# Token-and-value stage: the values summed on TensorE from diagonal matrices, and the scan moved to the end of the iteration

## Chip, cores and metric

One core of one Trainium2 chip runs the program. The metric is the device time of one execution in microseconds; of several runs the median is given.

## The reference, cut to what matters

32 batches of 500 rows with 128 features pass through a small tower. The change touches the first stage alone, which computes h from the token tables, adds a gated scan to it, and routes each row to two of 64 experts:

```python
g = layer_norm(emb_table[gene], gamma_g, beta_g)                  # gathered rows
v = layer_norm(w_val[None] * value[..., None] + b_val[None], gamma_v, beta_v)
h = g + v
x = layernorm(h)
gates, cands = sigmoid(x @ Wg.T + bg), tanh(x @ Wc.T + bc)
h = h + scan(h_t = (1 - gates) * h_(t-1) + gates * cands)         # along the 500 rows
x = layernorm(h)
top_scores, top_idx = top_k(sigmoid(x @ gate_w.T), 2)             # of 64 experts
pos = rank of each (row, choice) among those of its expert        # 256 slots each
...                                                               # experts, attention, last layer
```

The layer norm of a value row has a closed form. With w and b centred and multiplied by gamma_v, and r the reciprocal root of the row's variance, it is w * (value * r) + b * r + beta. The kernel has w and b as `w_cv` and `b_cv`, value * r as `v_scale`, r as `v_rstd`, and the sum of both betas as `beta`.

## The kernel before

`front` is the first stage. A batch is four chunks (C) of 125 rows (T) on the partitions; a tile of a batch is 125 x 4 x 128. The stage is a software pipeline written out by hand: `pipeline` calls each engine's `body` for iterations 1 to 39, and `it(k)` in it is the batch that lies k iterations back, so one iteration works on up to ten batches at different points of their way. Each engine runs the steps of its `body` in the order written, and semaphores alone tie the engines together. A batch goes this way (k is the lag):

- k = -1 and 0: GpSimd gathers the embedding rows with four indirect DMAs (`gather`, L273); VectorE takes their statistics (L531), folded at k = 1 (L537).
- k = 1: ScalarE scales the values (`scale_values`, L358 and L359): four activations of `w_cv` into `vn` and four of `b_cv` into `bn`.
- k = 2: ScalarE normalizes g into `gn` (L347); GpSimd multiplies it by gamma (`scale_by_gamma`, L280) and adds beta to `vn` (`add_beta`, L285); VectorE adds `bn` to `vn` (`sum_values`, L544) and then `gn` and `vn` into h (`sum_h`, L549).
- k = 3 and 4: statistics of h, normalization into `xn` (L347), transposes on TensorE (`transpose_x`, L465), copy by ScalarE (`copy_xt`, L342), products of the gates (`gate_products`, L494 and L495), sigmoid and tanh (`gates`, L323 and L324).
- k = 5: VectorE makes the inflow (`flow`, L554) and scans (`scan_gates`, L561), TensorE turns the scan back (`transpose_scan`, L428), VectorE adds it to h (`add_scan`, L567) and takes statistics again.
- k = 6: normalization into `x3`, transposes (`transpose_x3`, L457), copy (`copy_x3t`, L336), logits (`logits`, L486).
- k = 7: VectorE takes the top two (L574, L582), turns the experts into numbers, one-hot rows and a mask (L588, L596, L601); TensorE counts ranks by products with triangles and ones (`rank`, and after the reading `count_rest`, both L432); VectorE reads and sums them (L606, L612) and marks five of eight slot rows (`mark_slots`, L620).
- k = 8: ScalarE marks the other three (`mark_rest`, L375 and L381) and tags rows (`tag_row`, L367), GpSimd tags tiles (`tag_tile`, L293), TensorE adds the batch to the map of slots (`place`, L476).

All norms of one iteration share one root: VectorE writes `spread` (L644), GpSimd raises it to the power -0.5 (`root`, L297), VectorE makes `shift` (L653), and ScalarE uses these in the next iteration.

The order within an iteration is, on VectorE: flow and scan (5), statistics of h (3), folds, addition of the scan (5), its statistics, `spread`, top two (7), statistics of g (0), `shift`, route (7), `sum_values` and `sum_h` (2), read and sum ranks, mark slots (7). On ScalarE: three norms, `copy_xt` (4), `tag_row` (8), `copy_x3t` (6), `mark_rest` (8), `scale_values` (1), `gates` (4), `scores` (7). On TensorE: `transpose_x` (4), `transpose_scan` (5), `transpose_x3` (6), `gate_products` (4), `place` (8), `rank` (7), `logits` (6), `count_rest` (7). On GpSimd: two gathers (-1), a wait for the scan of batch (5), gamma and beta (2), `tag_tile` (8), `root`, two gathers (-1). SP stores rows and transposed rows of batch (6).

PSUM has eight banks: two for transposes, two for the products of the gates, one for the scan turned back, one for logits, one for the ranks, one for the map of slots, which is summed over all batches.

`setup` runs ahead of the pipeline. Its GpSimd part writes constants between the gathers of batch 0 and those of batches 1 and 2, which come last on this engine; its VectorE part makes `w_cv`, `b_cv`, `beta`, `v_rstd` and `v_scale`.

## Time and profile before

| | us |
|---|---|
| median of 3 runs | 1704.94 (1703.94 to 1705.29) |
| profiled execution, its own time | 1703.34 |
| span of its instructions | 1701.60 |
| VectorE busy | 1384.3 (81%) |
| TensorE busy | 1350.1 (79%) |
| ScalarE busy | 1207.2 (71%) |
| GpSimd busy | 1101.6 (65%) |
| mean granted TensorE clock | 0.904 of full |

The first stage's pipeline takes the stretch from about 29 us to 494 us; experts and attention follow. "Busy" is the time in which an engine runs an instruction; an instruction's row gives its start, its length and, in brackets, how long the engine sat idle before it and whose signal ended that. Where two instructions follow each other, the start of the next can lie before the end of the last, since they overlap in the pipe: the distance from start to start is what one costs. A matmul in f32 has two records for a product, a transpose one.

### The profile page before, as it was taken

What the parts mean: (1) busy time and instruction counts of PE and PEld (TensorE: products, weight loads), DVE (VectorE), ACT (ScalarE), POOL (GpSimd) and SP (SyncE); (2) the same over time, 40 slices, a digit from 0 to 9 for tenths busy, and PEclk for the clock granted to TensorE, in tenths of its full rate; (3) what the DMA queues carried; (4) which work ended last, traced back from release to release, by engine and by line L of the source; (5) the groups of instructions that cost most, each with busy time, mean ns of one, the idle gap of its engine ahead of it and who ended that gap; (6) DMA issues with size and microseconds to landing.
All of it is one profiled execution on the core that took longest, in us unless ns stands there. A gap on an engine that the chain in (4) does not pass through costs nothing.

```text
span 1701.6 us, 25422 instructions
## 1 busy us (share of the span) xinstructions
PE 1350.1 (79%) x7435; PEld 683.7 (40%) x7435; DVE 1384.3 (81%) x3549; ACT 1207.2 (71%) x2630; POOL 1101.6 (65%) x959
## 2 busy tenths in 40 slices
PE   0356766666559996048999999999999999999996
PEld 0244444444336664023444444444444444444442
DVE  4599999999845555148999999999999999999882
ACT  2689999999734442016878787878787878787876
POOL 6888888886237774876567676666666676765111
PEclk9878777887869998557999999999999999999998
DMA  2122212221126773146374747464646465555430
GB/s 53 35 59 60 66 55 59 60 66 46 49 77 181 190 202 110 29 60 79 53 91 60 86 64 89 62 81 66 84 61 77 63 80 61 74 66 71 60 49 19
DMA packets 175126, 125.65 MB, mean 74 GB/s; under 512 B 53713, under 2 KB 169020, under 8 KB 174988
## 3 DMA queue, kind: packets, MB, share of 16 engines
q1 hardware_dynamic: 140172, 98.67, 35.2%
q0 software_dynamic: 34816, 25.35, 7.5%
q8 instruction: 61, 1.00, 0.3%
q14 instruction: 77, 0.63, 0.1%
HBM read 48.90 MB, written 32.96 MB: 48 GB/s over the span
## 4 chain that ended last, share of the span: by engine, by line
PE 28%; DVE 21%; issue 6%; POOL 3%; DMA 1%; SPq 1%; ACT 0%; POOLq 0%; ACTq 0%
DVE top L1499 12%; PE max_ps L1341 8%; PE s_ps L1354 8%; PE o_ps L1372 8%; DVE h L1517 4%; PE misc L1330 2%; POOL y_pairs L1184 2%; PE misc L1322 1%; DVE top_parts L1507 1%; DVE o L1546 1%; DMA q_st<-top_rows 1%; SPq L1255 1%; DVE c_stats L1525 1%; DVE o_inv L1541 1%; DVE c_mom L1532 1%
## 5 line engine op out<-in xcount | busy, mean ns | idle before, releaser
L1417 ACT ACTIVATE p<-s_ps 125x500 f32<-125x500 f32 x1024 | 553.2, 590 | 163.5 <-PE s_ps L1354 154.4
L1499 DVE TENSOR_REDUCE top<-max_ps 125x2 f32<-125x1000 f32 x512 | 599.4, 1189 | 60.1 <-PE max_ps L1341 54.7
L1341 PE MATMUL max_ps<-k_st,q_st 96*125 96x500 bf16 x1024 | 391.7, 386 | 28.0 <-DVE top L1499 14.4
L1354 PE MATMUL s_ps<-q_st,k_st 98*125 98x500 bf16 x1024 | 402.0, 394 | 9.4 <-DMA q_st<-top_rows 5.4
L1184 POOL DMA_INDIRECT y_pairs<-y_slots,slots_i x256 | 328.4, 1283 | 72.0 <-issue 72.0
L1372 PE MATMUL o_ps<-p,v 125*17 125x500 f32 x2048 | 264.0, 588 | 0.3
L1354 PEld LDWEIGHTS s_ps<-q_st,k_st 98*125 98x125 bf16 x1024 | 138.1, 135 | 294.8 <-ACT p L1417 201.7
L1341 PEld LDWEIGHTS max_ps<-k_st,q_st 96*125 96x125 bf16 x1024 | 141.7, 139 | 102.1 <-DVE top L1499 46.6
L1194 POOL TENSOR_TENSOR c_rstd<-c_var,minus_half 125x4 f32<-125x4 f32 x64 | 66.0, 1031 | 162.7 <-DVE c_var L1536 161.8
L273 POOL DMA_INDIRECT g<-in_L_tok_emb_table,ids_t x116 | 149.3, 1287 | 32.9 <-issue 32.0
L925 POOL DMA_INDIRECT xs<-x_rows,who x128 | 120.9, 944 | 48.5 <-issue 37.8
L1436 ACT ACTIVATE x<-h,c_shift,c_rstd 125x128 f32<-125x128 f32 x128 | 56.2, 498 | 62.7 <-DVE c_shift L1586 62.7
L1517 DVE SCALAR_TENSOR_TENSOR h<-y_pairs,top_scores,h 125x128 f32<-125x128 f32 x128 | 75.0, 628 | 17.1 <-DMA y_pairs<-y_slots,slots_i 17.1
L465 PE MATMUL a_bank<-ident,xn 125*128 125x125 f32 x128 | 25.9, 337 | 77.0 <-ACT xn L347 77.0
L297 POOL TENSOR_TENSOR rstd<-spread,half_down 125x12 f32<-125x12 f32 (+2 forms) x36 | 75.3, 2092 | 14.4 <-DVE spread L644 11.2
L1029 DVE TENSOR_TENSOR s_hid<-s_sig,b_bank 128x500 f32<-128x500 f32 x32 | 21.6, 675 | 69.8 <-ACT s_sig L1008 68.1
L1525 DVE BATCH_NORM_STATS2 c_stats<-h 125x6 f32<-125x128 f32 x256 | 60.4, 279 | 21.8 <-POOL h L1213 19.1
L1372 PEld LDWEIGHTS o_ps<-p,v 125*17 125x17 f32 x2048 | 34.3, 95 | 96.2 <-issue 94.5
L432 PE MATMUL a_bank<-mask,ones 125*125 125x192 bf16 (+2 forms) x192 | 28.0, 260 | 54.5 <-DVE mask L601 42.5
L1219 POOL TENSOR_TENSOR h<-h,o 125x512 f32<-125x512 f32 x32 | 40.4, 1263 | 47.2 <-DVE o L1546 47.0
L1330 PE MATMUL misc<-x_t,w_t 128*128 128x500 f32 x128 | 67.7, 610 | 2.1 <-DVE rest L1553 1.5
L280 POOL TENSOR_TENSOR gn<-gn,gamma_g 125x512 f32<-125x512 f32 x32 | 40.7, 1271 | 41.6 <-DVE scan L561 41.4
(186 smaller groups left out, 2709.7 us busy)
## 6 DMA issues: line engine op xcount, KB each, us to landing
q_st<-q_parts SPq DMA_DIRECT2D x192, 125.0 KB
k_st<-k_parts SPq DMA_DIRECT2D x192, 125.0 KB, 7.5
y_slots<-y SPq DMA_DIRECT2D x32, 256.0 KB
x_rows<-x SPq DMA_DIRECT2D x32, 250.0 KB
x_t<-x_t SPq DMA_DIRECT2D x32, 250.0 KB, 2.5
xt<-x_t SPq DMA_DIRECT2D x32, 250.0 KB
out_h<-res SPq DMA_DIRECT2D x32, 250.0 KB
w<-in_L_ffn_w SPq DMA_DIRECT2D x96, 64.0 KB
```

Source lines behind the costliest of these rows:

```text
L273: pool.indirect_dma_start(out=g[:, s.q4, c, :], out_offset=None, in_=io["L0_tok_emb_table"], in_offset=bass.IndirectOffsetOnAxis(ap=ids_t[ ...
L297: pool.tensor_tensor(rstd[:, now.q2, norms, :], spread[:, norms, :], half_down[:, norms, :], ALU.pow).then_inc(rstd_ready, 1)
L925: pool.indirect_dma_start(out=xs[:, s.q4, u, :], out_offset=None, in_=dram["x_rows"], in_offset=bass.IndirectOffsetOnAxis(ap=keep["who"][: ...
L1184: pool.indirect_dma_start(out=y[:, s.q2, j, :], out_offset=None, in_=dram["y_slots"], in_offset=bass.IndirectOffsetOnAxis(ap=slots_i[:, ti ...
L1330: pe.matmul(misc[:, :L], w_t[:, 3 + a, :], x4_t[:, s.q4 ^ a, :], start=True, stop=True).then_inc((q_ready, k_ready)[a], 1)
L1341: last = pe.matmul(max_ps[:T, t % 2, k, :L], q_st[:NROW, s.q4, head, c * T:(c + 1) * T], k_st[:NROW, s.q4 ^ 1, head, :], start=True, stop= ...
L1354: pe.matmul(s_ps[:T, k, :L], k_st[:, s.q4 ^ 1, head, c * T:(c + 1) * T], q_st[:, s.q4, head, :], start=True, stop=True).then_inc(products, 1)
L1372: last = pe.matmul(o_ps[32 * j:32 * j + DH + 1, :L], v[:, s.q4 ^ 1, c, head, :], p[:, unit % 2, j, k, :], start=c == 0, stop=c == 3, skip_ ...
L1417: act.activation(p[:, t // 4 % 2, t % 4, k, :], s_ps[:T, k, :L], ACT.Exp, scale=float(D) ** -0.5).then_inc(exps, 1)
L1499: dve.tensor_reduce(top[:, t // 8, t // 2 % 4, t % 2 * 2:t % 2 * 2 + 2], max_ps[:T, t % 2, :, :L], axis=AX.X, op=ALU.max, negate=True).the ...
L1517: last = dve.scalar_tensor_tensor(out=here, in0=y[:, s.q2, 2 * c, :], scalar=share[:, bass.ds(tile(s) + c, 1), 0:1], in1=here, op0=ALU.mul ...
L1525: taken = n.done(dve.bn_stats(c_stats[:, norm, c, :], h[:, bass.ds(tile(s) + c, 1), :]))
```

## The change

- Values: `vn` and `bn` go. ScalarE scales the identity instead, by `v_scale` into `w_diag` and by `v_rstd` into `b_diag`, diagonal matrices of 125 columns. TensorE multiplies them with `w_cv` and `b_cv` into one PSUM bank (`value_ps`), two f32 products for each chunk, in a new step `sum_values` at k = 2, first in its order. `b_cv` and `b_diag` have a 126th partition, with beta in the one and ones in the other, so that beta is added by the second product. GpSimd's `add_beta` and VectorE's `sum_values` go; `sum_h` reads the values from PSUM.
- Banks: the map of slots moves into columns 256 to 511 of the ranks' bank, which one product with zeros opens for both.
- Order on VectorE: flow and scan move from the head of the iteration, at k = 5, to its end, at k = 4, between the mask and the reading of the ranks; `sum_h` moves between the statistics of g and `shift`.
- Order on ScalarE: `gates` ahead of `scale_values`. On TensorE: `transpose_scan` (now k = 4) after `rank`, then `count_rest`, then `logits`.
- GpSimd waits for the marks of batch (8) in place of the scan of batch (5).
- Setup: GpSimd fills `b_diag` with ones and a longer `no_mask` with zeros; SP moves the row of beta to the 126th partition after VectorE has made it.

```diff
@@ -139,7 +139,7 @@
         w_cv = sb("w_cv", [T, C, D])
-        b_cv = sb("b_cv", [T, C, D])
+        b_cv = sb("b_cv", [T + 1, C, D])
         gamma_g = sb("gamma_g", [T, D])
@@ -161,8 +161,8 @@
         gn = sb("gn", [T, 2, C, D])
-        vn = sb("vn", [T, 2, C, D])
-        bn = sb("bn", [T, 2, C, D])
+        w_diag = sb("w_diag", [T, 2, C, T])
+        b_diag = sb("b_diag", [T + 1, 2, C, T])
         stats = sb("stats", [T, 3, C, 6])
@@ -189,8 +189,8 @@
         rank_e = sb("rank_e", [T, C, 2, E])
-        no_mask = sb("no_mask", [T, C * E], BF16)
-        xt_ps, gate_ps, cand_ps, scan_ps, x3t_ps, logit_ps, rank_ps, where_ps = banks
+        no_mask = sb("no_mask", [T, 512], BF16)
+        xt_ps, gate_ps, cand_ps, scan_ps, x3t_ps, logit_ps, rank_ps, value_ps = banks
 
@@ -198,7 +198,7 @@
         gamma_done = sem("gamma_done")
-        beta_added = sem("beta_added")
+        values_ready = sem("values_ready")
         row_tagged = sem("row_tagged")
@@ -280,11 +280,6 @@
 
-            def add_beta(s):
-                pool.wait_ge(values_scaled, s.b + 1)
-                pool.tensor_tensor(vn[:, s.q2, :, :], vn[:, s.q2, :, :], bc(beta[:, :], 1, C, [T, C, D]),
-                                   ALU.add).then_inc(beta_added, 1)
-
             def tag_tile(s):
@@ -300,11 +295,10 @@
                     gather(s, 0, 2)
-                if s := it(5):
-                    pool.wait_ge(scanned, s.b + 1)
+                if s := it(8):
+                    pool.wait_ge(at_ready, s.b + 1)
                 if s := it(2):
                     scale_by_gamma(s)
-                    add_beta(s)
                 if s := it(8):
@@ -353,10 +347,10 @@
                 if s.after(2):
-                    act.wait_ge(h_summed, s.b - 1)
-                for c in range(C):
-                    act.activation(vn[:, s.q2, c, :], w_cv[:, c, :], ACT.Copy, scale=v_scale[:, s.tile() + c:s.tile() + c + 1])
-                    last = act.activation(bn[:, s.q2, c, :], b_cv[:, c, :], ACT.Copy,
+                    act.wait_ge(values_ready, s.b - 1)
+                for c in range(C):
+                    act.activation(w_diag[:, s.q2, c, :], ident[:T, :T], ACT.Copy, scale=v_scale[:, s.tile() + c:s.tile() + c + 1])
+                    last = act.activation(b_diag[:T, s.q2, c, :], ident[:T, :T], ACT.Copy,
                                           scale=v_rstd[:, s.tile() + c:s.tile() + c + 1])
@@ -405,20 +399,30 @@
                     mark_rest(s)
+                if s := it(4):
+                    gates(s)
                 if s := it(1):
                     scale_values(s)
-                if s := it(4):
-                    gates(s)
                 if s := it(7):
...
             act.wait_ge(placed, B)
-            act.copy(where[:, :], where_ps[:, :CAP]).then_inc(where_copied, 1)
+            act.copy(where[:, :], rank_ps[:, CAP:]).then_inc(where_copied, 1)
 
...
         def _(pe):
-            pe.matmul(rank_ps[:T, :C * E], ones[:, :], no_mask[:, :], start=True, stop=False, skip_group_check=True)
+            pe.matmul(rank_ps[:, :], no_mask[:, :128], no_mask[:, :], start=True, stop=False, skip_group_check=True)
+
+            def sum_values(s):
+
+                pe.wait_ge(values_scaled, s.b + 1)
+                if s.after(1):
+                    pe.wait_ge(h_summed, s.b)
+                for c in range(C):
+                    pe.matmul(value_ps[:T, c * D:(c + 1) * D], w_diag[:, s.q2, c, :], w_cv[:, c, :], start=True, stop=False)
+                    last = pe.matmul(value_ps[:T, c * D:(c + 1) * D], b_diag[:, s.q2, c, :], b_cv[:, c, :], start=False, stop=True)
+                last.then_inc(values_ready, 1)
 
@@ -473,9 +477,8 @@
                     for k in range(2):
-                        last = pe.matmul(where_ps[:, :CAP], tagged[:, s.q2, c, k, :, :].rearrange("p a e -> p (a e)"),
-                                         at[:, s.q2, 2 * c + k, :], start=s.b == 0 and c == 0 and k == 0,
-                                         stop=s.b == B - 1 and c == C - 1 and k == 1, skip_group_check=True)
+                        last = pe.matmul(rank_ps[:, CAP:], tagged[:, s.q2, c, k, :, :].rearrange("p a e -> p (a e)"),
+                                         at[:, s.q2, 2 * c + k, :], start=False, stop=False, skip_group_check=True)
                 last.then_inc(placed, 1)
@@ -495,10 +498,10 @@
             def body(it):
+                if s := it(2):
+                    sum_values(s)
                 if s := it(4):
                     transpose_x(s)
-                if s := it(5):
-                    transpose_scan(s)
                 if s := it(6):
@@ -507,10 +510,12 @@
                     rank(s)
+                if s := it(4):
+                    transpose_scan(s)
+                if s := it(7):
+                    count_rest(s)
                 if s := it(6):
                     logits(s)
-                if s := it(7):
-                    count_rest(s)
 
@@ -539,15 +544,11 @@
 
-            def sum_values(s):
-                dve.wait_ge(beta_added, s.b + 1)
-                return n.done(dve.tensor_tensor(vn[:, s.q2, :, :], vn[:, s.q2, :, :], bn[:, s.q2, :, :], ALU.add))
-
-            def sum_h(s, scaled):
-                dve.wait_ge(dve_done, scaled)
+            def sum_h(s):
+                dve.wait_ge(values_ready, s.b + 1)
                 dve.wait_ge(gamma_done, s.b + 1)
-                dve.tensor_tensor(h[:, bass.ds(s.tile(), C), :], gn[:, s.q2, :, :], vn[:, s.q2, :, :],
-                                  ALU.add).then_inc(h_summed, 1)
+                dve.tensor_tensor(h[:, bass.ds(s.tile(), C), :], gn[:, s.q2, :, :],
+                                  value_ps[:T, :].rearrange("p (c d) -> p c d", c=C), ALU.add).then_inc(h_summed, 1)
 
@@ -624,10 +625,8 @@
             def body(it):
-                now, rows, folding, summing, summed, scanning, routed = it.now, it(0), it(1), it(2), it(3), it(5), it(7)
+                now, rows, folding, summing, summed, flowing, scanned_b, routed = it.now, it(0), it(1), it(2), it(3), it(4), it(5), it(7)
                 norms = norms_of(it)
-                if scanning:
-                    scan_gates(scanning, flow(scanning))
                 if summed:
@@ -635,10 +634,10 @@
                     fold_stats(1, now, h_taken)
-                if scanning:
-                    add_scan(scanning)
-                    dve.wait_ge(scan_added, scanning.b + 1)
-                    fold_stats(2, now, take_stats(h_rows(scanning), 2))
+                if scanned_b:
+                    add_scan(scanned_b)
+                    dve.wait_ge(scan_added, scanned_b.b + 1)
+                    fold_stats(2, now, take_stats(h_rows(scanned_b), 2))
                 if norms:
@@ -648,14 +647,16 @@
                     g_taken.append(take_stats(lambda c: g[:, rows.q4, c, :], 0))
+                if summing:
+                    sum_h(summing)
                 if norms:
...
                     route(routed, experts_as_floats(routed, found))
-                if summing:
-                    sum_h(summing, sum_values(summing))
+                if flowing:
+                    scan_gates(flowing, flow(flowing))
                 if routed:
@@ -703,9 +704,9 @@
         square = sb("square", [T, NT])
-        loaded, values_loaded, made, transposed, copied, done, rooted, var_ready, tags_made, ids_loaded, ids_turned, ids_set, ident_set = (sem(n) for n in (
+        loaded, values_loaded, made, transposed, copied, done, rooted, var_ready, tags_made, ids_loaded, ids_turned, ids_set, ident_set, beta_set, beta_moved = (sem(n) for n in (
             "loaded", "values_loaded", "made", "transposed", "copied", "done", "rooted", "var_ready", "tags_made",
-            "ids_loaded", "ids_turned", "ids_set", "ident_set"))
+            "ids_loaded", "ids_turned", "ids_set", "ident_set", "beta_set", "beta_moved"))
         weights = [(io["L0_attn_Wg"], 128), (io["L0_attn_Wc"], 128), (io["L0_ffn_gate_w"], E), (io["L1_attn_q_w"], 128),
@@ -723,6 +724,9 @@
             sp.dma_start(bias[:, 1:2], io["L0_attn_bc"].rearrange("(p a) -> p a", a=1)).then_inc(loaded, 16)
+            sp.wait_ge(beta_set, 1)
+            sp.dma_start(b_cv[T:T + 1, :, :], bc(beta[0:1, :], 1, C, [1, C, D])).then_inc(beta_moved, 16)
+            sp.wait_ge(beta_moved, 16)
 
@@ -761,14 +765,15 @@
             pool.memset(own["no_mask"][:, :], 0.0).then_inc(made, 1)
+            pool.memset(own["b_diag"][:, :, :, :], 1.0).then_inc(tags_made, 1)
             pool.affine_select(out=own["fold"][:, :], in_=own["fold"][:, :], compare_op=ALU.not_equal, fill=1.0,
                                base=0, pattern=[[-1, E]], channel_multiplier=1).then_inc(tags_made, 1)
-            pool.wait_ge(tags_made, 6)
+            pool.wait_ge(tags_made, 7)
             pool.affine_select(out=own["fold"][:, :], in_=own["fold"][:, :], compare_op=ALU.not_equal, fill=float(T),
...
                 gather(b)
-            pool.wait_ge(tags_made, 7)
+            pool.wait_ge(tags_made, 8)
             pool.wait_ge(made, 10)
@@ -812,8 +817,8 @@
             n.done(dve.tensor_tensor(w_cv[:, :, :], wv[:, :, :], gv, ALU.mult))
-            n.done(dve.tensor_tensor(b_cv[:, :, :], bv[:, :, :], gv, ALU.mult))
-            n.done(dve.tensor_tensor(beta[:, :], betas[:, 0, :], betas[:, 1, :], ALU.add))
+            n.done(dve.tensor_tensor(b_cv[:T, :, :], bv[:, :, :], gv, ALU.mult))
+            dve.tensor_tensor(beta[:, :], betas[:, 0, :], betas[:, 1, :], ALU.add).then_inc(beta_set, 1)
             dve.wait_ge(transposed, 7)
```

## Rows read from the trace of the kernel before

**Rows 1.** Windows: start:end, us, busy us of PE, PEld, DVE, ACT, POOL; granted clock, DMA share, GB/s.

```profile
28.80:96.50 67.70, 21.23 (x61) 12.67 (x61) 42.59 (x169) 45.05 (x120) 59.22 (x41) 0.84 0.14 37
135.00:435.00 300.00, 197.94 (x924) 128.38 (x923) 286.32 (x1212) 275.49 (x691) 235.70 (x175) 0.80 0.20 58
```

**Rows 2.** Timeline of VectorE, the shift in two iterations that lie 25 apart.

```profile
109.52 0.17 DVE L653 SCALAR_TENSOR_TENSOR shift<-moments,rstd 125x12 f32<-125x12 f32 x1 [0.19 <-POOL rstd L297]
...
434.87 0.17 DVE L653 SCALAR_TENSOR_TENSOR shift<-moments,rstd 125x8 f32<-125x8 f32 x1 [0.30 <-POOL rstd L297]
```

**Rows 3.** Timeline of VectorE in one period: start, us, instruction, idle before it.

```profile
349.75 0.67 DVE L554 SCALAR_TENSOR_TENSOR inflow<-hold,cand 128x500 f32<-128x500 f32 x1
350.45 1.20 DVE L561 TENSOR_TENSOR_SCAN scan<-hold,inflow 128x500 f32<-128x500 f32 x1
351.57 0.84 DVE L531 BATCH_NORM_STATS2 stats<-h 125x6 f32<-125x128 f32 x4
...
357.68 0.17 DVE L653 SCALAR_TENSOR_TENSOR shift<-moments,rstd 125x12 f32<-125x12 f32 x1 [0.19 <-POOL rstd L297]
...
358.90 0.68 DVE L544 TENSOR_TENSOR vn<-vn,bn 125x512 f32<-125x512 f32 x1
359.62 0.69 DVE L549 TENSOR_TENSOR h<-gn,vn 125x512 f32<-125x512 f32 x1
360.23 0.68 DVE L606 TENSOR_TENSOR rank_e<-hot,a_bank 125x512 f32<-125x512 bf16 x1
```

**Rows 4.** Timeline of ScalarE in the same period.

```profile
351.56 0.56 ACT L342 COPY xn_t<-a_bank 128x500 f32<-128x500 f32 x1
...
353.79 0.58 ACT L336 COPY x_t<-a_bank 128x500 f32<-128x500 f32 x1 [1.04 <-PE a_bank L457]
...
356.44 0.39 ACT L358 ACTIVATE vn<-w_cv,v_scale 125x128 f32<-125x128 f32 x1
...
358.77 0.66 ACT L323 ACTIVATE hold<-a_bank,bias 128x500 f32<-128x500 f32 x1
359.33 0.66 ACT L324 ACTIVATE cand<-a_bank,bias 128x500 f32<-128x500 f32 x1
```

**Rows 5.** Timeline of TensorE: an earlier period with the clock low, and the same period.

```profile
241.91 1.86 PE L486 MATMUL a_bank<-w_t,x_t 128*125 128x128 f32 x8
...
249.13 1.88 PE L494 MATMUL a_bank<-xn_t,w_t 128*128 128x500 f32 x2
...
350.18 0.65 PE L465 MATMUL a_bank<-ident,xn 125*128 125x125 f32 x4 [1.74 <-ACT xn L347]
351.70 1.22 PE L428 MATMUL a_bank<-ident,scan 128*125 128x128 f32 x4 [0.88 <-DVE scan L561]
...
359.39 1.04 PE L486 MATMUL a_bank<-w_t,x_t 128*125 128x128 f32 x8
360.96 0.41 PE L432 MATMUL a_bank<-mask,ones 125*125 125x64 bf16 x3 [0.53 <-DVE rank_e L606]
```

**Rows 6.** Windows, columns as in rows 1: a stretch with the clock at half.

```profile
241.97:248.79 6.82, 4.99 (x24) 4.25 (x24) 6.67 (x24) 5.50 (x14) 5.15 (x5) 0.50 0.22 52
```

**Rows 7.** Timelines of GpSimd and VectorE while filling, and GpSimd in the steady state.

```profile
61.70 2.08 POOL L273 DMA_INDIRECT g<-in_L_tok_emb_table,ids_t  x1 [0.30 <-issue]
64.08 1.21 POOL L273 DMA_INDIRECT g<-in_L_tok_emb_table,ids_t  x1 [0.30 <-issue]
...
66.92 2.44 DVE L644 TENSOR_SCALAR spread<-moments 125x12 f32<-125x12 f32 x1
...
68.06 1.26 POOL L285 TENSOR_TENSOR vn<-vn,beta 125x512 f32<-125x512 f32 x1
...
354.19 1.04 POOL L293 TENSOR_TENSOR tagged<-hot,tile_no 125x512 bf16<-125x512 bf16 x1
355.33 2.31 POOL L297 TENSOR_TENSOR rstd<-spread,half_down 125x12 f32<-125x12 f32 x1
```

**Rows 8.** Timeline of GpSimd in setup.

```profile
12.30 0.30 POOL L763 MEMSET no_mask<- 125x256 bf16 x1
```

## The prediction

> **What bounds the kernel now.** I read the windows by stage first. From 135 to 435 us the first stage is in its steady state: VectorE is busy 286 of 300 us, ScalarE 275, GpSimd 236, TensorE 198, and TensorE's granted clock is 0.80, so about 40% of the time is at 1.2 GHz and the rest at 2.4 GHz [rows 1]. The later stages have no line in the diff; I take them as they are. The periods are counted by the shift, which VectorE computes once an iteration: 25 intervals lie between its runs at 109.52 and 434.87, 13.01 us each [rows 2]. Before that the pipeline fills, in some six intervals, and there the engine with the least idle time is GpSimd: 59.2 of 67.7 us [rows 1].
>
> Next come VectorE's instructions of one period in order of time. They follow each other without a wait but for 0.19 us, before the shift, for GpSimd's root [rows 3]. So VectorE is the bound in the steady state, and what leaves it shortens the period until another loop closes. That is the whole question, because the next loop is near. ScalarE, read in the same way, waits once in a period, 1.04 us, for TensorE's transposes ahead of a copy [rows 4]. TensorE has gaps, and the same products take 1.04 or 1.86 us by the clock that it is granted [rows 5]; a window of the lower level alone is [rows 6].
>
> **What goes from VectorE.** The sum of the values, from 358.90 to the next start at 359.62, costs 0.72 us a period and is removed [rows 3]. The sum into h stays, its second input now in PSUM. The nearest row is the product read for the ranks, as wide and with one input in PSUM: 0.68 against 0.69 us [rows 3], so nothing is added. It now stands between the statistics of g and the shift and covers the wait of 0.19. The floor of VectorE is 13.01 - 0.72 - 0.19 = 12.1 us; with a few hundredths for new hand-overs 12.15.
>
> **What TensorE gets.** Eight f32 products of 128 columns a period. The logits are four of this very form: 1.04 us at the full level, 1.86 at the half [rows 5], of which by their pitch about 0.9 and 1.65 pass before the next work starts. So the new step takes 1.8 us at 2.4 GHz and 3.3 at 1.2 GHz. ScalarE's eight scalings stay eight, of 125 columns for 128: nothing gained.
>
> **The loop that closes.** The new order makes a ring that the old one had not. VectorE's flow of a batch needs the gates of the same iteration; then the transposes of the scan, the rest of the count, the logits, the new sums and the transposes of x stand on TensorE in one row, each behind the one before; only after them can ScalarE copy x, and it has the tag, the second copy, the marks and the gates to do in order before VectorE's next flow starts. From a flow at 0: the flow's start to the scan's 0.70, scan 1.20, hand-over 0.05: 1.95 [rows 3, 5]. The product read for the ranks starts 1.82 after the flow and takes 0.68 [rows 3], so the count may go on at 2.55, when the scan's transposes (half a microsecond at the full level) are through. Count 0.5, logits 0.9, sums 1.8, transposes of x 0.65 [rows 5] end at 6.4. On ScalarE 8.43 us lie between the copy's start at 351.56 and the gates' end at 359.99; 1.04 of them is the wait and 2.33 are the scalings, which now come behind the gates, so 5.05 are left [rows 4]. The ring is 11.4 us, 0.7 under VectorE's floor. With TensorE at the half level in the whole row the five steps take 1.0, 0.8, 1.65, 3.3 and 1.1 us [rows 5] (the count by less than twice its full length), they end at 9.8, and the ring is 14.9 us. The products of the gates (two pairs of up to 1.88 us overlapping to 3.4 [rows 5]) lie beside ScalarE's tag, copy and marks, 3.4 us too [rows 4], and add nothing.
>
> **How often the level is low.** This the trace cannot say; I bound it. At full speed TensorE's old steps need some 5.8 of 13 us, idle 56%; with the sums 7.6 of about 12.6, idle 40%. The 40% of time at the low level scaled by 40/56 are 29%. Spread evenly, the ring is 11.4 + 0.29 x 3.5 = 12.4 us; in lumps, where 29% of the periods have the whole row at the low level and the others none, the mean is 12.15 + 0.29 x 2.75 = 12.95. A low stretch of half a period [rows 6] lies between these; I take 12.7. Gain: 25 x (13.01 - 12.7) = 7.8 us, with ends 1.5 (12.95) and 15 (12.4).
>
> **Filling.** GpSimd loses the addition of beta, 1.26 us [rows 7], in each of the six intervals in which it hardly pauses: 7.6 us, ends 5 and 8. In the steady state that addition is hidden and counts for nothing.
>
> **Waits and moves.** GpSimd's wait for the scan becomes one for the marks, the last work of VectorE's iteration; behind it stand the scaling by gamma, the tile tag and the root. Gamma (as long as beta) and the tag of 1.04 end 2.4 us after VectorE's first statistics; the old root starts 3.76 after them (355.33 against 351.57), so nobody waits [rows 3, 7]. The scan now runs beside the gathers. Where it did so while the pipeline filled, one gather took 2.08 for 1.21 us [rows 7]. With that, GpSimd's round in the steady state is root 2.5, four gathers at 1.5 with their issue, 0.9 for the stretch, gamma 1.25 and tag 1.1: 11.8 us, under 12.15 by little. The Trainium skill (GPSIMD Engine Reference, 8. Key points) says that GpSimd shares its SBUF interfaces with VectorE and contends with VectorE's instructions that have two SBUF inputs or run in a 2-port mode; the trace agrees, by the long gather and by the spread of 2.44 us beside two additions of GpSimd [rows 7]. ScalarE's gates move ahead of its scalings: the same instructions, and TensorE's sums read these one iteration on, with slack. SP's queue in the loop is unchanged. The slot map keeps its eight products in another bank.
>
> **Setup.** GpSimd writes 1,000 f32 columns and 256 bf16 columns more. The nearest row, 256 columns in 0.30 us [rows 8], gives at most 1.2 ns a column and, without a start-up of 0.1, 0.8: 1.0 to 1.5 us for both, ends 0 (if another engine ends setup) and 1.5. Eight gathers of 1.5 us are still behind it on this engine and put it last, so I count 1.1. SP's move of beta's row waits for VectorE, but these gathers cover it. The emptying of the pipeline I cost at nothing, within 2 us either way: the sum is gone there, but the logits stand behind the count.
>
> **The sum** is made against the profiled execution, 1703.34 us around a span of 1701.60: - 7.8 - 7.6 + 1.1 = - 14.3, so 1689.0. The median of the three runs, 1704.94, is 1.6 above; the forecast for a median is 1690.5, and alone it ranges from 1683 to 1697.
>
> **Rivals.** (a) *VectorE stays the bound*, because the level is full wherever the ring needs it: 12.15 us. 25 x 0.86 = 21.5, with filling and setup 28.0: 1677. For it: eight more products close gaps. Against: 40% of the time is low now, and TensorE still pauses twice a period, for the marks and for the scan. The Trainium skill (TensorE: Matmul & The Clock Gate, Part 1) has the half rate as the default that sustained activity releases; by that rule this case is nearer than my scaling makes it. (b) *The ring takes all of the steady gain*, 13.0 us: only filling and setup are left, 1698.5. For it: the lumped bound is 12.95. (c) *GpSimd is late*: stretched gathers push gamma and the tag into VectorE's spread, which then waits for the tag's end as it did for beta's while filling. A spread longer by 0.75 makes 12.9 us: 2.8 + 6.5 gained, 1695.6. (d) *Slower*: the ring at the low level in half of its periods. The mean is 12.15 + 0.5 x 2.75 = 13.5 us, 12.3 us lost against 6.5 gained: 1710.7; it decides from a period of 13.4 on. Against: TensorE's idle share falls. (e) *Nothing comes of it*: a period of 13.1 to 13.4, which eats what filling gives: 1705.
>
> **Chances.** Forecast 0.50, (a) 0.20, (b) 0.13, (c) 0.04, (d) 0.07, (e) 0.06. A measurement can tell some 0.2%, 3.4 us, from no change; the forecast, (a), (b) and (c) lie below 1701.5, so faster 0.86 (0.87 less a hair for their upper ends), same 0.07, slower 0.07. The range from 1677 to 1701 holds the forecast, (b), (c) and half of (a).
>
> **What would show it.** Right: VectorE with a pause ahead of the flow in some periods only, ended by ScalarE's gates; periods of 12.15 where TensorE's row from the scan's transposes to those of x is at the full level, and 13 to 15 where it is not; a clock of 0.85 to 0.9 in the steady state; filling intervals shorter by 1.2 us. Wrong: no pause before the flow at all (a), a spread over 0.5 us (c), a clock no higher than 0.80 (d), a pause before the new sum into h, or a setup longer by over 2 us.

## The result and the profile after

The changed kernel takes 1680.72 us as the median of its runs (1680.01 to 1685.67) against 1704.44 for the kernel before on the same chip, a ratio of 0.9866 with an interval of 0.9852 to 0.9880: some 23.7 us faster, where 14.3 were forecast. A second measurement gave 0.9871 (0.9856 to 0.9886). The profiled execution is the slowest one shown, 1685.67 us around a span of 1683.8, so its rows can explain about 18 of the 24 us; the rest lies in runs without a trace.

The page of the changed kernel, its span and busy times:

```profile
span 1683.8 us, 26413 instructions
...
PE 1378.1 (82%) x7947; PEld 738.9 (44%) x7947; DVE 1347.9 (80%) x3517; ACT 1204.6 (72%) x2630; POOL 1073.2 (64%) x928
```

VectorE and GpSimd have 32 instructions less, by 36 and 28 us of busy time; TensorE has 512 records more and 28 us. Those totals don't give the time. The windows of the changed kernel do (columns as in rows 1), the steady state first, then a stretch with the clock low and the one behind it:

```profile
135.00:435.00 300.00, 211.98 (x1323) 162.99 (x1321) 272.68 (x1226) 281.04 (x703) 212.78 (x149) 0.91 0.21 61
...
315.00:321.80 6.80, 5.60 (x27) 5.60 (x28) 6.63 (x30) 6.22 (x19) 5.71 (x5) 0.50 0.16 38
321.90:352.60 30.70, 21.07 (x142) 15.10 (x141) 27.71 (x128) 29.46 (x73) 24.41 (x17) 1.00 0.24 69
```

Against [rows 1] the clock is 0.91 for 0.80, ScalarE is now the busiest engine (281 for 275 us), and VectorE has 27 us of idle time for 14. Where that idle time lies is in VectorE's timeline, each flow and the scan behind it, and VectorE's waits from 135 to 435 us (in total, times, longest):

```profile
302.36 0.68 DVE L555 SCALAR_TENSOR_TENSOR inflow<-hold,cand 128x500 f32<-128x500 f32 x1
303.07 1.20 DVE L562 TENSOR_TENSOR_SCAN scan<-hold,inflow 128x500 f32<-128x500 f32 x1
314.23 0.68 DVE L555 SCALAR_TENSOR_TENSOR inflow<-hold,cand 128x500 f32<-128x500 f32 x1
328.03 0.68 DVE L555 SCALAR_TENSOR_TENSOR inflow<-hold,cand 128x500 f32<-128x500 f32 x1 [2.02 <-ACT cand L318]
339.91 0.68 DVE L555 SCALAR_TENSOR_TENSOR inflow<-hold,cand 128x500 f32<-128x500 f32 x1
```

```profile
DVE inflow L555 <- ACT cand L318: 17.4, 9, 2.4
```

The flows are 11.87, 13.80 and 11.88 us apart, and the steady state repeats in threes: two short periods and a long one in which VectorE waits 2.0 us for the gates. The low stretch comes once in each three, 6.8 of 37.5 us. TensorE's timeline shows the forecast row of work in it, first in a short period, then in a long one:

```profile
304.33 0.70 PE L432 MATMUL a_bank<-ident,scan 128*125 128x128 f32 x4 [1.49 <-DVE scan L562]
...
305.27 1.04 PE L489 MATMUL a_bank<-w_t,x_t 128*125 128x128 f32 x8
306.14 0.38 PE L423 MATMUL a_bank<-w_cv,w_diag 125*125 125x128 f32 x2
...
307.90 0.61 PE L469 MATMUL a_bank<-ident,xn 125*128 125x125 f32 x4
...
316.20 1.22 PE L432 MATMUL a_bank<-ident,scan 128*125 128x128 f32 x4 [1.49 <-DVE scan L562]
...
317.79 1.92 PE L489 MATMUL a_bank<-w_t,x_t 128*125 128x128 f32 x8
319.50 0.63 PE L423 MATMUL a_bank<-w_cv,w_diag 125*125 125x128 f32 x2
...
322.41 0.59 PE L469 MATMUL a_bank<-ident,xn 125*128 125x125 f32 x4
```

From the flow to the end of x's transposes 6.15 us pass in the short period (302.36 to 308.51) and 8.77 in the long one (314.23 to 323.00). ScalarE's copy waits for them:

```profile
323.04 0.58 ACT L336 COPY xn_t<-a_bank 128x500 f32<-128x500 f32 x1 [1.82 <-PE a_bank L469]
```

In the short period nothing waits for TensorE's row. The same copy starts at 309.25, right behind ScalarE's norms, while the transposes were through at 308.51. What holds VectorE there is ScalarE's own work: the mask costs 0.21 us from start to start in [rows 3], so the flow could start at 302.18, but the gates end only at 302.33 and it starts at 302.36. Rows of ScalarE, then of VectorE:

```profile
301.66 0.67 ACT L318 ACTIVATE cand<-a_bank,bias 128x500 f32<-128x500 f32 x1
309.25 0.56 ACT L336 COPY xn_t<-a_bank 128x500 f32<-128x500 f32 x1
```

```profile
301.97 0.29 DVE L602 TENSOR_TENSOR mask<-hot 125x256 bf16<-125x256 bf16 x1
```

So ScalarE sets the short period of 11.87 us, and the ring through TensorE the long one of 13.80; the last runs below test the first, and the sums moved, the logits early and the filled gaps the second.

Where the span changed, by VectorE's shifts (36 runs before from 31.55 us, after from 33.33):

| stretch | before | after | difference |
|---|---|---|---|
| start to the first shift | 31.6 | 33.3 | + 1.8 |
| six intervals while filling | 64.9 | 54.6 | - 10.3 |
| 25 intervals of full work | 326.2 | 311.6 | - 14.6 |
| last four intervals | 46.0 | 44.9 | - 1.1 |
| last shift to the slots' copy | 25.6 | 28.3 | + 2.7 |
| experts, attention, last layer | 1207.4 | 1211.1 | + 3.7 |

The last line has no cause in the change that I can show: the second profile has 3.1 us there, the kernel with the filled gaps 2.7, and the other experiments lie between - 1.1 and + 1.4.

### The profile page after: what moved, and what is told of

Its sections match the earlier page's. It is cut to its first block, busy times and chain, and to the rows that moved or that the text cites. A ratio compares the mean times of both kernels' runs of the same rounds, so it can differ in the third digit from the quotient of the medians.

```text
span 1683.8 us, 26413 instructions
## 1 busy us (share of the span) xinstructions
PE 1378.1 (82%) x7947; PEld 738.9 (44%) x7947; DVE 1347.9 (80%) x3517; ACT 1204.6 (72%) x2630; POOL 1073.2 (64%) x928
## 4 chain that ended last, share of the span: by engine, by line
PE 29%; DVE 18%; issue 6%; DMA 3%; POOL 3%; SPq 1%; ACT 0%; POOLq 0%; ACTq 0%
DVE top L1504 11%; PE s_ps L1359 9%; PE max_ps L1346 8%; PE o_ps L1377 8%; DVE h L1522 3%; DMA q_st<-top_rows 3%; PE misc L1335 2%; POOL y_pairs L1189 2%; PE misc L1327 1%; DVE top_parts L1512 1%; DVE o L1551 1%; SPq L1260 1%; DVE c_stats L1530 1%; DVE c_mom L1537 1%; DVE o_inv L1546 1%
## 5 line engine op out<-in xcount | busy, mean ns | idle before, releaser
L273 POOL DMA_INDIRECT g<-in_L_tok_emb_table,ids_t x116 | 156.6, 1350 | 32.9 <-issue 32.9
L480 PE MATMUL a_bank<-at,tagged 125*128 125x256 bf16 x256 | 36.4, 289 | 48.7 <-issue 43.8
L432 PE MATMUL a_bank<-ident,scan 128*125 128x128 f32 x128 | 29.2, 364 | 55.5 <-DVE scan L562 55.5
L423 PE MATMUL a_bank<-w_cv,w_diag 125*125 125x128 f32 x256 | 61.1, 328 | 8.3 <-DVE h L550 6.4
```

What stands on the lines that cost most here:

```text
L273: pool.indirect_dma_start(out=g[:, s.q4, c, :], out_offset=None, in_=io["L0_tok_emb_table"], in_offset=bass.IndirectOffsetOnAxis(ap=ids_t[ ...
```

## Experiments

Every kernel was measured beside the kernel before, and the ratios are to that one. "Mean period" is over the 25 intervals or, where said, the twenty in their middle.

**The changed kernel again.** 

> The changed kernel once more, for an interval and a second profile. In the first one the steady state ran in threes, two periods of 11.88 us and one of 13.8, and the whole stage from the first shift to the last took 26.0 us less than before, of which the end of the stage, the setup and the later stages took back 8. My theory, that a ring through TensorE's row closes only while its clock is low, expects the same threes again, a mean of 12.5 us, and a ratio of 0.985 to 0.988 against the kernel before.

Measured: 1681.95 us, ratio 0.9871 (0.9856 to 0.9886). The threes came again, after three periods of 13.1, 12.8 and 12.8 at the start: mean 12.52.

**The sums behind the gates' products.**

```diff
-                if s := it(2):
-                    sum_values(s)
                 if s := it(4):
                     transpose_x(s)
...
                     gate_products(s)
+                if s := it(2):
+                    sum_values(s)
```

> TensorE's sums of the values stand behind the products of the gates in place of first in the iteration; all else as changed. Ring theory: the sums (1.8 us at the full level, 3.4 at the half) leave the ring, which is then 9.6 us at the full level and 11.6 at the half, both under VectorE's 11.88, so the pause ahead of the flow goes, every period is 11.9, and the kernel gains some 24 x 0.64 = 15 us on the changed one (near 1665). Rival (the clock alone): the pauses come from a low level wherever it lies, through the gates' own products and the marks, and moving the sums leaves one period in three at 13 us or more. Second rival: the sum into h now waits for its values and VectorE's pause only changes its place, gain under 5 us.

Measured: 1675.71 us, ratio 0.9832 (0.9819 to 0.9846), 5 to 6 us under the changed kernel where 15 were expected. The steady state did as the ring theory said: no wait ahead of the flow, periods of 11.89 and 12.0 by turns. The clock from 135 to 385 us stayed at 0.91, so it isn't a higher level that did it. The second rival held in small: VectorE now waits for the values ahead of the sum into h, 3.3 us in 11 waits over the same stretch. Missed was the filling, where the gates' products come late and the sums with them. VectorE's timeline there:

```profile
69.97 0.69 DVE L550 TENSOR_TENSOR h<-gn,a_bank 125x512 f32<-125x512 f32 x1 [4.36 <-PE a_bank L424]
83.08 0.69 DVE L550 TENSOR_TENSOR h<-gn,a_bank 125x512 f32<-125x512 f32 x1 [6.30 <-PE a_bank L424]
```

The first eight intervals took 87.0 us for 78.0 and 80.4 in the two profiles of the changed kernel. What the move wins later it pays in part here.

**The sums twice.**

```diff
-                for c in range(C):
+                for c in [*range(C), *range(C)]:
                     pe.matmul(value_ps[...], w_diag[...], w_cv[...], start=True, stop=False)
                     last = pe.matmul(value_ps[...], b_diag[...], b_cv[...], start=False, stop=True)
```

> The changed kernel with every product of the values' sums issued twice into the same place (the second pass starts the accumulation anew, so the result stays). Ring theory: 1.8 us more on the ring at the full level, so it is 13.0 to 13.2 us in all periods and the mean is 13.1 to 13.8: 15 to 30 us slower than the changed kernel, near 1700 to 1710. Rival (TensorE has 2.9 us of gaps in a period and takes eight more products in them): no more than 5 us slower, or faster by a clock that stays at the full level.

Measured: 1731.56 us, ratio 1.0153 (1.0134 to 1.0173). Slower as the ring has it, by 50 us for the 15 to 30 expected: periods of 12.9, 14.6, 15.0 and 15.3, VectorE's waits nearly all ahead of the flow (42.1 us in 18 waits from 135 to 385, and 1.5 in 4 for the values). 12.9 is the ring at the full level; the others carry the doubled work at the low one (clock 0.90), which the expectation had left to few periods. Eight products more find no gap of TensorE's to hide in.

**Without GpSimd's addition of beta,** from the kernel before.

```diff
                     scale_by_gamma(s)
-                    add_beta(s)
...
-                dve.wait_ge(beta_added, s.b + 1)
+                dve.wait_ge(values_scaled, s.b + 1)
```

> The kernel before without GpSimd's addition of beta (left out of the result), VectorE's sum of the values waiting for ScalarE's scalings alone. Filling theory: GpSimd bounds the six filling intervals, each falls by 1.26 us or more (the spread of 2.44 us beside two additions goes too), and the steady period stays at 13.0: 7.5 to 11 us faster than the kernel before, near 1695. Rival: the steady state gains as well, since the spread runs beside the tile tag: 0.1 us a period, 2.5 us more.

Measured: 1693.54 us, ratio 0.9943 (0.9928 to 0.9958). The six filling intervals fell from 64.9 to 57.6 us, 1.2 us or one beta each: the filling theory held. The steady period fell too, from 13.06 to 12.94, where that theory had it stay: the tag ends earlier and no longer stands beside the spread, as the rival said.

**The values' part alone,** the flow and the scan at their old place at the head of VectorE's iteration, and no longer at its end. The edit is to the changed kernel; its parts are VectorE's, TensorE's and GpSimd's, in this order.

```diff
-                now, rows, folding, summing, summed, flowing, scanned_b, routed = it.now, it(0), it(1), it(2), it(3), it(4), it(5), it(7)
+                now, rows, folding, summing, summed, flowing, scanned_b, routed = it.now, it(0), it(1), it(2), it(3), it(5), it(5), it(7)
                 norms = norms_of(it)
+                if flowing:
+                    scan_gates(flowing, flow(flowing))
                 if summed:
...
-                if flowing:
-                    scan_gates(flowing, flow(flowing))
...
                     transpose_x(s)
+                if s := it(5):
+                    transpose_scan(s)
...
-                if s := it(4):
-                    transpose_scan(s)
-                if s := it(7):
-                    count_rest(s)
                 if s := it(6):
                     logits(s)
+                if s := it(7):
+                    count_rest(s)
...
-                if s := it(8):
-                    pool.wait_ge(at_ready, s.b + 1)
+                if s := it(5):
+                    pool.wait_ge(scanned, s.b + 1)
```

> The changed kernel with flow and scan back at the head of VectorE's iteration (k = 5), the scan's transposes and the logits at their old places on TensorE, and GpSimd waiting for the scan: the values' part of the change alone. Ring theory: without the flow inside the iteration there is no ring through the sums; VectorE is without pause at 12.1 to 12.2 us in every period, which is under the changed kernel's mean of 12.5. So 1673 to 1680, not slower than the changed kernel, and the move of the scan is a loss here, unless it pays while the pipeline fills. Rival (the move of the scan brings the gain): 13.0 us stay and the time is 1695 or more.

Measured: 1709.74 us, ratio 1.0034 (1.0022 to 1.0046): slower than the kernel before. My theory of this case fell. Every period is 13.65 us, with a low stretch of 6.8 in each, and VectorE waits twice. Its timeline:

```profile
302.94 0.69 DVE L568 TENSOR_TENSOR h<-h,a_bank 125x512 f32<-125x512 f32 x1 [0.69 <-PE a_bank L432]
...
308.90 0.29 DVE L602 TENSOR_TENSOR mask<-hot 125x256 bf16<-125x256 bf16 x1
310.13 0.69 DVE L607 TENSOR_TENSOR rank_e<-hot,a_bank 125x512 f32<-125x512 bf16 x1 [0.94 <-PE a_bank L436]
```

In the kernel before, VectorE's two sums stood between the mask and the reading of the ranks [rows 3], 1.3 us under which TensorE made the ranks. The one sum is gone and the other moved away, so VectorE reads straight behind the mask and waits, here with the ranks' products at the low level. The other wait is for the scan's transposes, which stand behind the sums on TensorE.

**The order alone,** from the kernel before, the values left on GpSimd and VectorE. Flow and scan leave the head of VectorE's iteration and stand behind route, sum_values and sum_h; TensorE, ScalarE and the wait of GpSimd are as in the change.

```diff
+                if s := it(4):
+                    scan_gates(s, flow(s))
                 if routed:
                     read_rank(routed)
...
```

> The kernel before with the new order alone (flow and scan at the end at k = 4, the scan's transposes, the rest of the count and the logits in the new order, gates ahead of the scalings, GpSimd waiting for the marks); the values stay on GpSimd and VectorE. Ring theory: without the sums the ring is 9.6 us at the full level and 11.6 at the half, so VectorE has no pause and takes its 13.0 us less the shorter marks and spread, 12.8 to 13.0: 1695 to 1704. Rival (the new order makes the pause by itself, sums or not): one period in three at 14 or more and a time over 1704.

Measured: 1705.17 us, ratio 1.0007 (0.9998 to 1.0016): no difference. The period is 13.11, over the expected 12.8 to 13.0. The marks take 1.29 us here for 1.21 before, and GpSimd's gamma waits for them, so that its tag runs beside the spread, which takes 0.37 instead of 0.25. The gather beside the scan is long too, 2.16 us, but it and the one behind it end before the marks. No pause ahead of the flow: the order makes none without the sums in the row. In the timeline of GpSimd:

```profile
309.39 2.16 POOL L273 DMA_INDIRECT g<-in_L_tok_emb_table,ids_t  x1 [0.30 <-issue]
311.85 1.21 POOL L273 DMA_INDIRECT g<-in_L_tok_emb_table,ids_t  x1 [0.30 <-issue]
313.24 1.28 POOL L280 TENSOR_TENSOR gn<-gn,gamma_g 125x512 f32<-125x512 f32 x1 [0.18 <-DVE at L620]
```

**The values' part with the sum into h left behind the mask,** from the values' part alone.

```diff
-                if summing:
-                    sum_h(summing)
                 if norms:
                     dve.wait_ge(rstd_ready, now.b)
...
                     route(routed, experts_as_floats(routed, found))
+                if summing:
+                    sum_h(summing)
```

> The kernel with the values' part alone (13.65 us a period, VectorE waiting 0.94 for the ranks' products behind the mask and 0.69 for the scan's transposes), with the sum into h back between the mask and the reading of the ranks. Cover theory: 0.6 us of work between mask and reading hide most of the wait for the ranks, the shift waits 0.2 again, so a period is 13.0 to 13.3: 8 to 15 us faster than the values' part alone, near 1698. Rival (the period is set by TensorE's sums ahead of the scan's transposes, and the wait only moves): 13.5 us or more.

Measured: 1682.72 us, ratio 0.9876 (0.9861 to 0.9891). The cover theory held in kind, and the size was 27 us for the expected 8 to 15: the wait for the ranks fell to 0.3 us in half of the periods. What went beyond the expected size is that the wait for the scan's transposes went as well, from 13.1 us in 19 waits to 1.8 in 4 (135 to 385 us), and with it the lock in which each period had its low stretch at the same place (clock 0.86 for 0.75, mean period 12.58 over the middle twenty). How much of the 27 us is the cover and how much the clock, this run doesn't part. So the change's order isn't the only one that pays: what the values' part needs is some work between mask and ranks, and one old addition left where it stood is worth as much as the moved scan (0.9876 against 0.9866 and 0.9871).

**The logits early,** from the changed kernel.

```diff
+                if s := it(6):
+                    logits(s)
                 if s := it(4):
                     transpose_scan(s)
                 if s := it(7):
                     count_rest(s)
-                if s := it(6):
-                    logits(s)
```

> The changed kernel with the logits ahead of the scan's transposes, in the gap in which TensorE waits for the scan. Ring theory: 0.9 us less on the ring at the full level and 1.7 at the half. The long period of 13.8 falls to about 12.2 to 12.5 and the mean to 12.0 to 12.1: 9 to 12 us faster than the changed kernel, near 1670, a little more in the emptying stage, where VectorE waits for logits. Rival (the low level follows from the gaps, and a filled gap only shifts it): the mean stays at 12.4 to 12.5.

Measured: 1663.28 us, ratio 0.9758 (0.9745 to 0.9772). Mean period 11.96, the longest 12.5 to 12.6 behind a first one of 12.8. It is 17 to 19 us under the changed kernel: the 25 intervals give 12.7 to 14.1 us, and from there to the slots' copy it is 4 to 5.5 us faster, more than expected there.

**Both moves, the sums late only where all steps run,** from the logits early.

```diff
+                if (s := it(2)) and not it(8):
+                    sum_values(s)
...
                     gate_products(s)
+                if (s := it(2)) and it(8):
+                    sum_values(s)
```

> Logits ahead of the scan's transposes, and the values' sums behind the gates' products from the iteration on in which all steps run, first in order while the pipeline fills (where moving them cost 9 us against the changed kernel). Ring theory: filling as in the changed kernel (78 to 80 us for the first eight intervals), 11.9 us in every later period, so 14 to 17 us faster than the changed kernel, near 1665. Rival: VectorE now waits for the values at the low level, 12.2 us or more.

Measured: 1665.34 us, ratio 0.9774 (0.9761 to 0.9787). As expected in time, but no better than the logits early alone: one interval of 16.6 us where the two orders meet, and periods of 11.68 to 11.9 broken by one of 12.6 in four, VectorE waiting for the values at the low level: the rival held for that one. The mean, 11.97, is that of the logits early. Something other than the ring or VectorE was setting it.

**TensorE's gaps filled,** from the changed kernel.

```diff
+            def keep_busy(products):
+                for _ in range(products):
+                    pe.matmul(xt_ps[:, :128], ident[:, :], w_t[:, 0, :], start=True, stop=True)
...
                     gate_products(s)
+                if it(2) and it(7):
+                    keep_busy(6)
...
+                if it(2) and it(7):
+                    keep_busy(6)
                 if s := it(4):
                     transpose_scan(s)
```

> The changed kernel with twelve more f32 products a period of constant matrices into the bank of the transposes of x, six behind the gates' products and six ahead of the scan's transposes, in TensorE's two gaps of 1.4 to 1.5 us; nobody reads them. Clock theory: the long period comes from the low level alone. With the gaps filled the level stays full, the threes go, every period is 11.9 and the time falls by about 15 us to near 1667, though TensorE does 2.6 us more in each. Rival (the ring is too long by its work, not by the clock): twelve products more make it longer or leave 12.5, 1681 or more.

Measured: 1666.44 us, ratio 0.9772 (0.9759 to 0.9785). Behind a first interval of 14.2 us every period is 11.86 to 11.89; from 135 to 385 us the clock is 1.00 and no wait of VectorE is listed. The windows of the filled kernel, of the one with the logits early and of the last one below, 135 to 385 us:

```profile
135.00:385.00 250.00, 227.65 (x1683) 186.24 (x1682) 241.45 (x1098) 249.31 (x633) 202.87 (x142) 1.00 0.23 65
```

```profile
135.00:385.00 250.00, 179.35 (x1178) 127.92 (x1176) 240.05 (x1088) 248.08 (x629) 200.52 (x142) 0.98 0.22 64
```

```profile
135.00:385.00 250.00, 177.39 (x1196) 128.52 (x1196) 242.69 (x1095) 249.32 (x618) 199.83 (x142) 1.00 0.23 65
```

This is the sharpest of the runs: 2.6 us of useless products a period make the kernel 15 us faster, because the ring's work is short enough at 2.4 GHz and too long at 1.2. The Trainium skill (TensorE: Matmul & The Clock Gate, Part 1) says that the array's throttled state is the default and that activity releases it; the trace agrees, by 1.00 against 0.91. All three windows also show what is next, and what set the short period all along: ScalarE is busy 248 to 249 of 250 us.

**A scaling less on ScalarE,** from the logits early. 

> The kernel with the logits early, without ScalarE's scaling for the fourth chunk's b (left out of the result). ScalarE theory: where no pause for the ring is left, ScalarE's own work, 11.87 us, is the period, and VectorE without any pause would take 11.68. One scaling is 0.29 us: the mean falls from 11.96 to about 11.7, 5 to 6 us faster than the kernel with the logits early, near 1658. Rival (VectorE bounds at 11.87): no change, 1663.

```diff
-                    act.activation(w_diag[...], ident[...], ACT.Copy, scale=v_scale[...])
-                    last = act.activation(b_diag[...], ident[...], ACT.Copy, scale=v_rstd[...])
+                    last_w = act.activation(w_diag[...], ident[...], ACT.Copy, scale=v_scale[...])
+                    if c < C - 1:
+                        last = act.activation(b_diag[...], ident[...], ACT.Copy, scale=v_rstd[...])
+                    else:
+                        last = last_w
```

Measured: 1655.29 us, ratio 0.9713 (0.9700 to 0.9727): 8 us under the logits early for the 5 to 6 expected. Every period but the last is 11.67 to 11.70, with the clock at 0.95, and no wait ahead of the flow is left: this is VectorE without a pause. So ScalarE was the bound at 11.87, and not VectorE.

**The sigmoids of the top two behind the loop,** from the logits early.

```diff
-        top8 = sb("top8", [T, 2, C, 8])
+        top8 = sb("top8", [T, NT, 8])
...
-                if s := it(7):
-                    scores(s)
...
+            act.wait_ge(top_ready, B)
+            act.activation(keep["top_scores"][:, :, :], top8[:, :, 0:2], ACT.Sigmoid)
```

> The kernel with the logits early, and the top two's sigmoids taken once behind the loop in place of once an iteration. By the ScalarE theory 0.10 us less a period, 24 to 32 times, so 2 to 3 us faster than with the logits early alone, near 1661; by the VectorE rival no change.

Measured: 1657.84 us, ratio 0.9723 (0.9710 to 0.9736), 5 us under the logits early for 2 to 3 expected; mean period 11.73, and all but the last 11.68 to 11.78 by ScalarE's 0.10 less. The clock is 1.00 here without a filler (0.98 with the logits early alone), and the periods of 12.5 are gone; that is the part beyond the 2 to 3 us, though nothing here shows why the clock rose. It computes the whole reference, and is the best kernel of the study: 46 us under the kernel before and 23 under the changed one.

## Why the prediction was right, and where its terms were off

The direction and the place of the new wait were as forecast: VectorE loses 0.72 and 0.19 us a period, a ring through TensorE closes while the clock is low, and shows as a pause ahead of the flow ended by ScalarE's gates. The ring's two lengths were well sized: 6.4 and 9.8 us to the end of x's transposes, measured 6.15 and 8.77, and 5.05 from there to the next flow, measured 5.03. Moving a step out of the row, doubling one and holding the clock up each moved it as a ring would. Two things were not as forecast. Between the long periods it is ScalarE and not VectorE that bounds, and the gain was mis-sized: the measured 1680.7 lies in the range of 1677 to 1701, but 2.3 us under the forecast's own 1683 to 1697, and nearer to rival (a) than to the forecast. In the profile the steady state gained 6.8 us more than forecast and filling 2.7 more, while setup, emptying and the later stages took 6.0 back; that these went against each other is luck. The terms:

- **Floor of VectorE: 12.15, measured 11.68, and ScalarE's own work, 11.87, above it.** The sum left out what the other instructions gain when GpSimd gets out of their way. The marks' step fell from 1.14 to 0.99 us, with no gather half-way through when they start, and the step of the spread from 0.17 to 0.08 with no tile tag beside it. Without the wait ahead of the shift the statistics of g also cost 0.77 instead of 0.86, and the folds ahead of the scan's addition 0.54 instead of 0.62; why the folds are shorter isn't shown. A second omission came on the other side: ScalarE's own work is its period of 13.05 less the wait of 1.04 [rows 4], 12.0 us, and no rival named it as a bound. With 12.15 for VectorE it couldn't have been one.
- **How often the level is low: 29%, measured 18%** (6.8 of 37.5 us). The long period was 13.8, not 14.9, since the low stretch ends within the row: the sums take 0.63 us a pair of records at first and 0.38 for their last two products. So the mean was 12.46 to 12.52 for the forecast 12.7, and the steady gain 13.2 to 14.6 us for 7.8.
- **Filling: 7.6, measured 10.3.** Beta alone is 7.3 by its experiment. The other 3 us lie in the gathers: the first one of four intervals takes 1.31 us where it took 1.76 beside VectorE's two additions, 1.8 us in all, and the second one of two intervals 1.21 and 1.58 where it took 2.08 beside the scan, 1.4 us. Without beta alone, with VectorE's additions in place, these gathers kept 1.76 and 2.08. That the sum's going shortens the first is argued, not tested. The order alone left filling as it was (64.87 us), so it isn't the wait for the scan.
- **Setup: 1.1, measured 1.4 and 1.8** in the two profiles. The constants took 1.15 us more, near the estimate, and three of the gathers behind them took 1.65, 1.56 and 1.28 us, where before one took 1.59 and the others 1.21 to 1.24. In the timeline of GpSimd:

```profile
12.47 0.52 POOL L767 MEMSET no_mask<- 125x512 bf16 x1
12.93 0.93 POOL L768 MEMSET b_diag<- 126x1000 f32 x1
...
16.56 1.65 POOL L739 DMA_INDIRECT g<-in_L_tok_emb_table,ids_t  x1 [0.30 <-issue]
```

- **Emptying: 0, within 2, measured + 1.6 and + 0.2.** The logits behind the count show there as two waits of VectorE of 0.8 us, in both profiles, which go when they stand early. The first:

```profile
451.56 0.63 DVE L575 MAX8 top<-a_bank 125x8 f32<-125x64 f32 x4 [0.81 <-PE a_bank L489]
```

- **Rivals.** (a) came nearest in time, 1677, but not in kind: the level was low in one period of three, and VectorE paused ahead of the flow. The time alone couldn't have told it from the forecast; the rows do. (b), (d) and (e) fell with a mean period of 12.5. (c) had its stretched gather, 1.67 us for 1.21, but the spread stayed at 0.17. The Trainium skill (GPSIMD Engine Reference, 8. Key points) has GpSimd contend with VectorE's instructions that have two SBUF inputs; the gathers beside the scan agree, and decided nothing in the steady state.
- **What the forecast did not see** is what the moved scan is for. It took the move as the price of the ring; the values' part alone showed that it also stands where two additions hid the ranks' products, and that without a cover there the change would have cost 6 us instead of winning 21 to 24.

Open is why the unprofiled runs of the changed kernel are by the median 5.5 and 3.7 us under the profiled ones; the later stages' 3 us may be part of it.

## What to carry to other kernels

When an instruction leaves the engine that bounds, ask what it was hiding: here one addition gave 0.72 us, and with the other moved as well a wait of 0.94 us came out. When work is added to an engine with gaps, look at whether it stands in a ring that runs through the others, and put into the gap what the ring doesn't need first; logits moved there by four lines won 17 to 19 us, some four fifths of what the whole change won. A ring that is short enough at the full clock and too long at the half one can be mended from either side: fill the gaps of the engine whose clock falls, or take steps out of the ring. And read every engine's own work as a bound, not only the busiest one's: here ScalarE's 11.87 us stood above VectorE's 11.68.

## What the runs showed of the hardware

- Twelve products of two records each, 0.11 us a record, put into TensorE's gaps and read by nobody, raised the granted clock of the steady state from 0.91 to 1.00 and took 15 us off.
- The low stretches of the clock can fall into step with the program: 6.8 us in every 37.5 in the changed kernel, and 6.8 in every 13.65 with the values' part alone, each time on the same instructions. With one VectorE addition of 0.7 us moved, that step was gone and the kernel 27 us faster.
- GpSimd and VectorE lengthen each other's instructions. A gather takes 1.21 to 1.31 us in the steady state and 1.48 to 2.16 where a scan runs beside it. Five marks of 256 bf16 columns take 1.21 us in the kernel before, where a gather is half-way when they start, 1.29 in the order alone, where one starts with them, and 1.07 in the changed kernel, where one starts 0.3 us behind them or none runs.
